# FFN weights loaded with a casting DMA straight into SBUF, in place of a staged bf16 copy in HBM

### What is the reference?

```python
def _layernorm(x, axis=-1, eps=1e-5): ...
def attn(x, Wq, Wk, Wv):               # B=8, N=4096, D=1024, one head
    q = einsum('bnd,kd->bnk', x, Wq); k = einsum('bnd,kd->bnk', x, Wk)
    v = einsum('bnd,vd->bnv', x, Wv)
    scores = einsum('bqk,bnk->bqn', q, k) / sqrt(1024)
    probs = softmax(where(causal_mask, -inf, scores))
    return einsum('bqn,bnv->bqv', probs, v)
def ffn(x, w1, b1, w2, b2, centroids, w_route):   # 8 experts of width 512, top 2
    logits = cosine(x, centroids) + x @ w_route.T
    gates = top_2_softmax(logits)
    h = gelu(einsum('bsd,edh->bseh', x, w1) + b1, approximate=False)
    return einsum('bse,bsed->bsd', gates, einsum('bseh,ehd->bsed', h, w2) + b2)
x = x + attn(_layernorm(x), Wq, Wk, Wv)
x = x + ffn(_layernorm(x), w1, b1, w2, b2, centroids, w_route)
```

### What was edited?

The bf16 copies of W1 and W2 in HBM, the staging buffer and its four semaphores go. In stage A2 the GpSimd queue now only issues the two stores of each tile. W1 and W2 are each read in four DMAs of the GpSimd queue, from the f32 inputs, cast to bf16 on the way into `arena`. The W1 loads stand on that queue behind the last tile's stores (before they stood on the SyncE queue), the W2 loads after them (before on the ScalarE queue, ahead of the GELUs).

```diff
-                def a2_gp_stage(gp, t=t):
-                    w1r = w1s_h.rearrange("(kd p) h -> p kd h", p=128)
-                    w2r = w2s_h.rearrange("(hc p) d -> p hc d", p=128)
-                    for c in (2 * t, 2 * t + 1):
-                        p = c % 2
-                        if c >= 2:
-                            gp.wait_ge(sSto[p].h, V["wso_%d" % (c - 2)])
...
-                        V["wsi_%d" % c] = sStg[p].inc(
-                            gp.dma_start(out=wstg[:, p, :], in_=src), 16)
-                        gp.wait_ge(sStg[p].h, V["wsi_%d" % c])
-                        V["wso_%d" % c] = sSto[p].inc(
-                            gp.dma_start(out=dst, in_=wstg[:, p, :]), 16)
...
-                blk.gpsimd(a2_gp_stage)
...
             emit_a2_tailA(NT - 1)
 
-            def c_sync_w1(sync):
-                sync.wait_ge(sPe.h, V["sc_last_7"])
-                sync.wait_ge(sSto[0].h, V["wso_w1_0"])
-                sync.wait_ge(sSto[1].h, V["wso_w1_1"])
+            def c_gp_w1e(gp):
+                gp.wait_ge(sPe.h, V["sc_last_7"])
+                w1r = w1s_h.rearrange("(kd p) h -> p kd h", p=128)
                 a1v = arena[:, 0:32768].rearrange("p (kd h) -> p kd h", kd=KD)
                 for part in range(4):
-                    V["w1_%d" % part] = sW1p[part].inc(sync.dma_start(
+                    V["w1_%d" % part] = sW1p[part].inc(gp.dma_start(
                         out=a1v[:, :, part * 1024:(part + 1) * 1024],
-                        in_=w1b_scr[:, :, part * 1024:(part + 1) * 1024]), 16)
-            blk.sync(c_sync_w1)
+                        in_=w1r[:, :, part * 1024:(part + 1) * 1024]), 16)
+            blk.gpsimd(c_gp_w1e)
 
             emit_a2_tailB(NT - 2)
             emit_a2_tailB(NT - 1)
 
-            def c_scal_w2(s):
-                s.wait_ge(sPe.h, ctx_done[NT - 1])
-                s.wait_ge(sSto[0].h, sSto[0].n)
-                s.wait_ge(sSto[1].h, sSto[1].n)
+            def c_gp_w2l(gp):
+                gp.wait_ge(sPe.h, ctx_done[NT - 1])
+                w2r = w2s_h.rearrange("(hc p) d -> p hc d", p=128)
                 a2v = arena[:, VOFF:VOFF + 32768].rearrange(
                     "p (hc d) -> p hc d", hc=32)
                 for part in range(4):
-                    sW2c.inc(s.dma_start(
+                    sW2c.inc(gp.dma_start(
                         out=a2v[:, part * 8:(part + 1) * 8, :],
-                        in_=w2b_scr[:, part * 8:(part + 1) * 8, :]), 16)
-            blk.scalar(c_scal_w2)
+                        in_=w2r[:, part * 8:(part + 1) * 8, :]), 16)
+            blk.gpsimd(c_gp_w2l)
```

More of the change, by code:

```diff
@@ L57, in build @@
     skind = "ExternalOutput" if debug_taps else "Internal"
-    w1b_scr = nc.dram_tensor("w1b_scr", [128, KD, 4096], BF16, kind="Internal").ap()
-    w2b_scr = nc.dram_tensor("w2b_scr", [128, 32, 1024], BF16, kind="Internal").ap()
     qt_scr = nc.dram_tensor("qt_scr", [8, 128, 4096], BF16, kind=skind).ap()
@@ L110, in build @@
         sB2 = Ctr("sB2")
-        sStg = [Ctr("sStg0"), Ctr("sStg1")]
-        sSto = [Ctr("sSto0"), Ctr("sSto1")]
         sSel = Ctr("sSel")
@@ L407, in build @@
             ln2Ts = Ea(nc.sbuf_tensor("ln2Ts", [128, 2, D], BF16))
-            wstg = Ea(nc.sbuf_tensor("wstg", [128, 2, 1024], BF16))
             psc = [Ea(nc.psum_tensor("psc0", [128, 512], F32)),
@@ L460, in emit_a2_tailA @@
                 blk.gpsimd(a2_gp_t)
-                def a2_gp_stage(gp, t=t):
-                    w1r = w1s_h.rearrange("(kd p) h -> p kd h", p=128)
-                    w2r = w2s_h.rearrange("(hc p) d -> p hc d", p=128)
-                    for c in (2 * t, 2 * t + 1):
-                        p = c % 2
-                        if c >= 2:
-                            gp.wait_ge(sSto[p].h, V["wso_%d" % (c - 2)])
[L469 to L475, removed]
-                        V["wsi_%d" % c] = sStg[p].inc(
-                            gp.dma_start(out=wstg[:, p, :], in_=src), 16)
-                        gp.wait_ge(sStg[p].h, V["wsi_%d" % c])
-                        V["wso_%d" % c] = sSto[p].inc(
-                            gp.dma_start(out=dst, in_=wstg[:, p, :]), 16)
-                        if c == 31:
-                            V["wso_w1_0"] = sSto[0].n
-                            V["wso_w1_1"] = sSto[1].n
-                blk.gpsimd(a2_gp_stage)
             def emit_a2_tailB(t):
```

### What does the profiler show before the change?

The page is one execution under the profiler, slowest core; times in us unless marked ns, Lnnn a source line. Parts: engine busy times, 40 slices in busy tenths (PEclk is TensorE's granted clock), DMA queues, the critical chain, the costliest instruction groups (busy, mean ns, idle before and its releaser), DMA issues.

```text
span 2387.0 us, 33062 instructions; the slowest of 8 cores (2353.3 to 2387.0 us)
## 1 busy us (share of the span) xinstructions
PE 1937.9 (81%) x12322; PEld 1144.2 (48%) x12448; DVE 603.2 (25%) x1654; ACT 575.8 (24%) x1236; POOL 150.3 (6%) x280
## 2 busy tenths in 40 slices
PE   3888888935666878888962998889888998989888
PEld 2665666612233434343431565555555565555554
DVE  2332222134324132232122222222222222222211
ACT  2334333312221221212100222222111222222111
POOL 0000000012111020111011000000000000000000
PEclk9999999977888989998875999999999999999999
DMA  8211111045455253433186301111111011111100
GB/s 157 66 57 60 62 54 56 26 135 151 107 142 136 68 150 81 96 89 89 27 208 176 119 33 45 36 45 45 44 45 45 18 36 36 45 45 45 45 19 18
DMA packets 51918, 176.39 MB, mean 74 GB/s; under 512 B 6162, under 2 KB 6162, under 8 KB 48178
## 3 DMA queue, kind: packets, MB, share of 16 engines
q0 software_dynamic: 31568, 90.21, 15.3%
q1 hardware_dynamic: 19618, 75.67, 10.4%
q10 hardware_dynamic: 576, 8.39, 0.9%
HBM read 130.22 MB, written 67.11 MB: 83 GB/s over the span
## 4 chain that ended last, share of the span: by engine, by line
PE 66%; DMA 12%; DVE 11%; issue 6%; ACT 3%; POOL 1%; DVEq 0%; ACTq 0%; SPq 0%; POOLq 0%
PE ph L861 20%; PE psc L566 10%; PE pout L909 10%; PE pqk L362 9%; PE pout L907 9%; DMA wstg<-w2s 4%; DMA x_scr<-x2b 3%; PE pctx L616 2%; PE pctx L618 2%; DMA wqkv<-wvT 2%; DMA wstg<-w1s 2%; DVE x2b L639 1%; DVE gbc L844 1%; PE pbc L835 1%; DVE stt L252 1%
## 5 line engine op out<-in xcount | busy, mean ns | idle before, releaser
L861 PE MATMUL ph<-ln2Tg,arena 128*128 128x256 bf16 x4096 | 490.0, 285 | 24.3 <-ACT hT L879 23.3
L861 PEld LDWEIGHTS ph<-ln2Tg,arena 128*128 128x128 bf16 x4096 | 387.4, 102 | 129.0 <-issue 33.3
L879 ACT ACTIVATE hT<-ph,b_s 128x256 bf16<-128x256 f32 x512 | 242.2, 473 | 799.0 <-PE ph L861 798.0
L909 PE MATMUL pout<-arena,hT 128*128 128x512 bf16 x1024 | 388.1, 379 | 24.7 <-DVE hT L888 23.0
L907 PE MATMUL pout<-arena,hT 128*128 128x512 bf16 x976 | 370.1, 379 | 0.0
L566 PE MATMUL psc<-qbuf,arena 128*128 128x512 bf16 x1127 | 273.6, 404 | 71.8 <-ACT probsT L579 62.3
L362 PE MATMUL pqk<-xlnT,wqkv 128*128 128x256 bf16 x2048 | 256.8, 292 | 69.8 <-ACT qstage L380 57.2
L362 PEld LDWEIGHTS pqk<-xlnT,wqkv 128*128 128x128 bf16 x2048 | 212.8, 105 | 114.6 <-issue 74.5
L616 PE MATMUL pctx<-arena,probsT 128*128 128x512 bf16 x504 | 207.5, 412 | 66.9 <-DVE x2b L639 66.9
L618 PE MATMUL pctx<-arena,probsT 128*128 128x512 bf16 x515 | 215.5, 418 | 38.4 <-DVE x2b L639 36.9
L888 DVE TENSOR_TENSOR hT<-hT,gbc 128x256 bf16<-128x256 bf16 x512 | 149.7, 292 | 366.2 <-ACT hT L879 366.2
(11 more groups left out here) (90 smaller groups left out, 1093.3 us busy)
## 6 DMA issues: line engine op xcount, KB each, us to landing
xbuf<-x SPq DMA_DIRECT2D x32, 512.0 KB, 3.5
xr<-x SPq DMA_DIRECT2D x32, 512.0 KB, 4.1
x_scr<-x2b POOLq DMA_DIRECT2D x32, 512.0 KB, 5.4
x2g<-x_scr SPq DMA_DIRECT2D x16, 1024.0 KB, 7.2
out<-outsb POOLq DMA_DIRECT2D x32, 512.0 KB, 2.9
qt_scr<-qstage POOLq DMA_DIRECT2D x16, 512.0 KB, 3.8
qbuf<-qt_scr SPq DMA_DIRECT2D x8, 1024.0 KB, 9.1
ln2t_scr<-ln2Ts POOLq DMA_DIRECT2D x32, 256.0 KB, 4.1
```

Source lines behind the costliest of these rows:

```text
L861: mm = pe.matmul(ph[hc % 2][:, 0:256], arena[:, kd * 4096 + hc * 128: kd * 4096 + hc * 128 + 128], ln2Tg[:, gc % 2, kd, :], start=(kd == 0 ...
L879: s.activation(hT[:, hc, :], ph[hc % 2][:, 0:256], AF.Gelu, bias=b1s[:, hc:hc + 1]))
L909: pe.matmul(pout[tl][:, 512:1024], lhs, arena[:, b + 512:b + 1024], start=(hc == 0), stop=False)
```

### What were the times without the change?

| what | value |
|---|---|
| time, two runs | 2403.58 and 2630.0 us |
| the profiled execution | 2388.55 us |
| its span, slowest core | 2387.0 us |
| spans of the 8 cores | 2353.3 to 2387.0 us |
| PE busy | 1937.9 us, 81% |
| DVE / ACT / POOL busy | 603.2 / 575.8 / 150.3 us |
| packets of the software DMA queue (q0) | 31568, 90.21 MB |
| HBM read / written | 130.22 / 67.11 MB |

### What happened to the run time?

Change in run time: -0.63%.

The changed kernel takes 2387.46 us (median of 44 runs) against 2405.82 us before (median of 42). The ratio is 0.9937 with a 95% interval of 0.9908 to 0.9966: about 15 us faster. Forecast were 2335 us, 53 us under the profiled execution of before, with a range of 2285 to 2385 us; a change within 2% had been given a chance of 0.32.

What follows compares the result with a forecast made beforehand. Staging and stores were taken to bound the attention stage, then the casting weight loads the handover to the FFN. 2388 - 125 + 65 = 2328 us, taken as 2335 for the clock; range 2285 to 2385 us.

Steps and rivals of the forecast that it cites:

- a gain of 125 us in the attention stage A2: Attention stage up to the last context tile: taking all the weight staging away gives back about 125 us.
- About 39 us come back in the last tile: Last attention tile: staging loads of 20.42 and 14.58 us go, PE has some 18 us of work; about 39 us return.
- Staging loads on the chain about six times, 86 us: Earlier attention tiles: pairs of staging loads of 11 to 15 us on the chain about six times, estimated at 86 us.
- tiles 14.7 us apart through the x_scr store: Attention tiles without staging on the chain: still 14.7 us apart, as the x_scr store and statistics remain.
- The price of the handover: Last x2b to first W2 matmul: eight casting loads take 105 to 145 us; loss 39 to 79 us, say 65.
- The fear that eight cores at once would get little more than half that rate: Handover, strongest opposing case: eight casting loads take 240 us, time about 2440 us; chance of slower overall 0.08.
- The allowance for the clock after the idle time: After the longer idle at the handover: clock allowance raising the forecast from 2328 to 2335 us.

### Why was the forecast right in direction and wrong in size?

**What failed.** The forecast was a gain of 125 us in the attention stage A2 less a loss of 65 us at the handover (from x2b of the last tile to the first W2 matmul), and 7 us for the clock. The loss was about right, 49.8 us. The gain was not: stage A2 ended 53.4 us earlier, not 125.

**Main cause of the measured time.** The gain in A2 went into the handover, where the eight casting loads now run while PE waits for them. At the first W2 matmul, means of the cores of one profiled execution each, the change is the sum of three steps, each shown by a kernel:

| step | first W2 matmul, us | difference |
|---|---|---|
| kernel before | 1319.2 | |
| staging out of stage A2 (bf16 copies made in A1, loads as before) | 1268.6 | -50.6 |
| the same bf16 loads moved to GpSimd's queue behind the last tile's stores | 1276.7 | +8.1 |
| loads read f32 and cast (the changed kernel) | 1315.6 | +38.9 |

The first kernel of these three ran at 0.9732 of the time before, the second at 0.9746, the changed one at 0.9937. The eight casting loads read 33.5 MB from 1194.5 to 1312.1 us with the DMA engines wholly busy (share 1.04), and PE, which needs all of W2 for the first group's second matmul, worked 39 of 118 us. The bf16 copy of the same weights took 80 us in the same place. What the staging had read beside the attention, at about 1 us a tile in the first 28 tiles, was now read while PE stood. Whether the 38.9 us are the price of the f32 bytes or of the cast itself is not shown, since the two were always changed together.

**"About 39 us come back in the last tile": misread, wrong.** The forecast took the 58.9 us between two x2b on the chain of waits for one tile. The chain shows only the pieces on its own path. Between the x2b at 1196.45 and the one at 1255.38 lies another tile's, which the chain leaves out; DVE's timeline of the kernel before has it:

```profile
1221.92 0.17 DVE L635 RECIPROCAL stt<-pctx 128x1 f32<-128x1 f32 x1 [15.45 <-DMA x_scr<-x2b]
1222.19 1.28 DVE L639 SCALAR_TENSOR_TENSOR x2b<-pctx,stt,xr 128x1024 f32<-128x1024 f32 x1
```

Two tiles took those 58.9 us, and without staging and loads beside them two tiles take 33.3 us. Mean of the cores, the two went from 54.5 to 33.3 us: 21 us. And 9 us of that is not the staging: in the kernel that keeps the early W1 load but has no staging, the same two took 42.3 us. W1's bf16 load was issued from 1201.7 us in the kernel before, 4 us before one staging load (5.4 us as a median) began the 20.42 us it took.

**"Staging loads on the chain about six times, 86 us": the step that failed most.** A length on the chain is what a wait lasted. Its removal gives only the distance to the path that ends next. The forecast named that next path, tiles 14.7 us apart through the x_scr store, and then did not subtract it. Measured from the first x2b to that of the third tile from the end: 687.5 us before, 655.1 after, so 32 us in 29 tiles. Within the groups of early tiles a tile had taken 14 to 17 us with the staging and took 12.5 to 15 without it. With a third x2b buffer added to the changed kernel they took 10.3 us, the 53.6 us that DVE had waited for the store were gone, and the last x2b came another 33.3 us earlier. So the loop of x2b, statistics, copy and store lay right behind the staging.

**Gain of A2, forecast 125 us, measured 53.4 us** (means of the cores; on the slowest core of each profile 1255.4 against 1182.1). Taking the numbers from the slowest core alone flattered the change: before, that core was 17 us behind the mean at its last x2b, and the spread between the cores (29 us before, 15 after) shrank too.

**The price of the handover was right.** Forecast: loads issued 17 us after the last x2b, 105 to 145 us for eight of them, the second matmul of the FFN (W2) 122 to 162 us after x2b. Measured: issued after 12 us, 118 us, 130.2 us. The loss against before, forecast 39 to 79 us, was 49.8. Pricing a load that does not exist yet from a like load in the same trace (three casting loads of 2 MB in 49.7 us, 16.6 each) came within 13% of the 14.7 us that each took. The fear that eight cores at once would get little more than half that rate did not come true; the three loads at the start, too, are made by all cores at once. The Trainium skill, "DMA: Bandwidth & Descriptors", section Bandwidth, puts the HBM limit per core at about 358 GB/s when both cores of a pair stream; by that the 33.5 MB would take an estimated 94 us. The trace has 118 us, so that figure is a bound here and no price.

**The allowance for the clock after the idle time** (7 us) was near by luck: the FFN from the first W2 matmul on took 4.7 us longer on the mean, but not because of the idle time. Six cores took 1047 to 1049 us, where all eight had taken 1049 to 1050 before; cores 2 and 3 took 1068 and 1073 us, with a clock dip late in the FFN (below).

**Sum.** With the measured 53 in place of 125 and 50 in place of 65, the forecast's own sum is 2388 - 53 + 50 = 2385 us; the profiled execution of the changed kernel took 2387.11.

### What carries over to other kernels?

A link on the chain of waits is an upper bound of what its removal gives. Before adding such links up, find the pace of the next path with it gone, and count the repetitions in the engine's timeline, since the chain hides pieces. Work that is moved off a busy stage must be priced where it lands: the staging beside the attention cost about 1 us a tile, the same f32 reads in front of a matmul that needs the last byte held it for most of their 118 us. Here converting the weights during A1, where it did not delay the stage (the first x2b came within 1 us of before), was worth 2.7% against the kernel before by the timed runs and 2.2% by the mean span of the profiled cores.

### What did the runs show of the hardware?

- A casting load took half as long again as a plain load of the same bf16 bytes, for twice the bytes read. 16.8 MB of bf16 written from f32 took 118 us (142 GB/s written, 284 GB/s read), from bf16 80 us (210 GB/s each way), at DMA shares of 1.04 and 0.94. So neither the bytes read alone nor the bytes written alone give its price. Whether HBM or the 16 DMA engines bound the cast was not tried.
- The choice of queue made little difference: moving 16.8 MB of loads from the SyncE and ScalarE queues to GpSimd's, and behind the last tile's stores, cost 8 us at the first W2 matmul. What the queue and what the later place cost was not parted. The Trainium skill, "DMA: Bandwidth & Descriptors", section Issuing engines are not separate DMA queues, says that the DMAs of all of them run on the same 16 engines. The small difference fits that, and does not show it.
- A 512 KB store that lands in 3.8 us alone took 8 to 14 us with 2 MB loads in flight, on the same queue (casting loads between the tiles) as on another (bf16 loads from SyncE's queue), and 31 us with most of the weight loads in flight. A 1 MB load of activations, 7.3 us as a median, took 22 to 26 us beside the bf16 load of W2.
- Pairs of neighbouring cores sometimes lose some 20 us in the FFN at a lower granted clock. In the profiled execution of the changed kernel cores 2 and 3 did, in another timed run cores 0 and 1 (2385.8 and 2386.2 us at a clock of 0.897 and 0.899, against 2357 to 2366 on the others). Windows of the W1 matmuls' line, core 3 and then core 0 (PE busy, PEld busy, PEclk, DMA share, GB/s):

```profile
1900.00:2000.00 100.00, 57.10 (x422) 46.42 (x420) 0.79 0.08 27
```
```profile
1900.00:2000.00 100.00, 51.71 (x459) 41.32 (x457) 0.97 0.09 27
```

Core 3 did 37 fewer matmuls in that stretch, at a mean clock of 0.79 against 0.97. These are means over 100 us between the two levels of 1.2 and 2.4 GHz (0.5 and 1), and both cores had been at work on the FFN since 1313 and 1316 us. With a third x2b buffer it fell on cores 0 and 1 (2355 and 2356 us, clock 0.895 and 0.896, against 2315 to 2343 on the others). What sets it off stays open. It is as large as the whole effect of the change, which is why the comparison above goes by means of the cores and by many timed runs.
